# Attention from products of weights, one key and value block for all heads, and probabilities in two f32r parts

## The chip, the core and the metric

One core of a Trainium2 chip runs the kernel. The metric is the device time of one execution in microseconds. Engines: PE is TensorE (PEld its weight loads), DVE is VectorE, ACT is ScalarE, POOL is GpSimd, SP issues the DMAs. PSUM has eight banks of 512 f32 columns, here `ps[:, 0]` to `ps[:, 7]`.

Two number formats matter. f32 is full precision; a matmul on f32 operands stands in the trace as two records. f32r is a rounded f32 that goes through the array in one record. A value x that has to keep its precision on f32r matmuls is split into a rounded part and the rest, high = round(x) and low = x - high, and two matmuls add both into the same PSUM bank.

## What is computed

A chain of five blocks on two batches of 1024 image tokens with 64 features, to which 77 text tokens are added, so 1101 tokens a batch: a token mixer without softmax, attention with eight heads, a feed-forward block on half of the tokens, a convolution along the tokens, and a mixture of eight experts. The change is in the attention:

```python
q = (x @ Wq + bq).reshape(b, t, h, e)
k = (x @ Wk + bk).reshape(b, t, h, e)
v = (x @ Wv + bv).reshape(b, t, h, e)
scores = jnp.einsum('bihe,bjhe->bhij', q, k) / jnp.sqrt(jnp.asarray(e, jnp.float32))
scores = jnp.where(j >= i, -jnp.inf, scores)
scores = jnp.where(i == 0, 0.0, scores)
att = jax.nn.softmax(scores, axis=-1)
att = jnp.where(i == 0, 0.0, att)
out = jnp.einsum('bhij,bjhe->bihe', att, v).reshape(b, t, h * e)
return out @ Wu + bu
```

x is the layer-normed input; a token sees only the tokens ahead of it.

## The kernel before

**Layout.** Tokens are padded to 1152, nine blocks of 128. The chunks of query columns are 384 wide, three a batch. One *slot* is one batch of one head, sixteen slots in all; slot 0, then a loop of seven rounds with two slots each, then slot 15.

**A slot's steps.** `STEPS` has 18 entries (chunk c, key block j <= 3c+2). `scores` (L779) makes the transposed scores of a step in one of three banks with two f32r matmuls: L791 takes `qs` and `ks` (both hold high and low part on 64 partitions each), L792 takes `ql` and `kh`, whose 65th row subtracts the maximum of the query. L794 adds the mask on the diagonal. ACT takes exp into `pt` (L552). `weigh` (L797) multiplies `pt` with the values of the head `vs` in f32 (L807), LAG = 2 steps later, into bank 6 or 7, 65 rows, the last of them the sum of the probabilities. When a chunk is through, ACT copies it (L559), PE turns it back (L816) and DVE divides and adds it to `h` (`output`, L1210 to L1218).

**Side work.** While slot w runs, PE, ACT and DVE prepare slot w+1 through the two banks 4 and 5: `project` (L751) makes queries and keys of the head, ACT rounds them (L543), DVE makes the low parts (`low_part`, L1187 to L1189), `scores_for_max` (L760, L769) makes the scores once more and DVE takes their maximum (L1198), 15 reduces, two a step in steps 7 to 14 (`MAX_AT`). The negated maxima are turned (L777) and SP copies them as a row into `ql` (L342). POOL cuts the weights of the head and copies its keys and values (`slices`, `copy_keys`, `copy_values`).

**Ahead of the loop.** The token mixer makes 32 blocks; each goes PE, DVE (L1086), ACT (L495), then the low part on POOL (two of three, L392) or DVE (L1073), then PE. Behind the first batch PE makes the products of Wv and Wu. Then comes the split of the later weights (L508, L396), the layer norm, the turned and split input `US` (`turn`, `high`, `low`), and the side work of slot 0, between which `values` (L738) makes the values of all heads, 18 pairs of matmuls 512 columns wide.

Each engine runs its own instructions in order; semaphores tie them together. The order around the change is written out by hand in the `slot` function of each engine, with `PROJECT_AT`, `MAX_AT`, `COPY_AT` and `BACK_AT` for the steps.

Of the kernel before, what the change touches and what calls it, by code (L numbers as in the profile page):

```python
# [66 lines left out]
TORDER = (2, 3, 0, 1)  # L67
TPROJ = (2, 3, "v", 0, 1)
# [40 lines left out]
def early_fusion(nc, ins, out):  # L109
    ctx = ExitStack()  # L110
    with ctx:
# [14 lines left out]
        ones = sb("ones", [P, P])  # L126
        identb = sb("identb", [P, P], BF16)
# [13 lines left out]
        WPH = sb("WPH", [P, NH * D], F32R)  # L141
        WPL = sb("WPL", [P, NH * D], F32R)
# [1303 lines left out]
```

## Time and profile before

| | us |
|---|---|
| median of 3 runs | 688.09 (687.61 to 688.13) |
| profiled execution, its own time | 687.37 |
| its span, first to last instruction | 685.6 |
| first scores of slot 0 | 122.30 |
| first scores of slot 15 | 471.78 |
| end of the attention | about 491 |

How to read the rows: a row of the timeline has start, length, engine, line, operation, what it writes and reads, and in brackets how long the engine had been idle and who released it. Neighbours of one line are merged (x2, x3; the length is then that of all). A matmul's record begins when it is handed over, so that the start of the next one tells more than its length. A row of the stretches has the length, then busy time and count of PE, PEld, DVE, ACT and POOL, the granted clock, the DMA share and GB/s.

### The profile page before, as it was taken

How to read it: one execution, taken by the hardware profiler on the slowest of the kernel's cores; microseconds unless marked ns; L12 is line 12 of the kernel's file. 1: busy time of each engine (PE TensorE's matmuls, PEld its weight loads, DVE VectorE, ACT ScalarE, POOL GpSimd, SP SyncE). 2: the span in 40 equal slices, each digit the busy share in tenths (PEclk: the TensorE clock that was granted, in tenths of full speed). 3: DMA queues.
4: the chain of work that ended last, by engine and by line, in shares of the span. 5: the costliest groups of instructions: out<-in, count | busy, mean ns of one | idle time of the engine just before them, and what ended most of it. 6: DMA issues, size and time to landing. Idle time of an engine off the chain costs nothing.

```text
span 685.6 us, 11409 instructions
## 1 busy us (share of the span) xinstructions
PE 598.0 (87%) x3520; PEld 438.2 (64%) x3520; DVE 458.1 (67%) x941; ACT 300.9 (44%) x630; POOL 97.9 (14%) x126
## 2 busy tenths in 40 slices
PE   4999258899999999999999999989599367999996
PEld 3675235566666666666666666656355366999995
DVE  4968677666776676667666766675378646575746
ACT  2445244654455445544554565434463205232321
POOL 1719430110111001101110011070010000000000
PEclk9989558999999999999999999989889658999998
DMA  8900220000000000000000000000000000000000
GB/s 259 227 2 2 56 66 0 2 2 1 1 0 0 0 0 0 0 0 0 0 0 0 0 0 0 0 0 1 0 1 1 1 0 1 1 1 15 1 0 16
DMA packets 14699, 11.34 MB, mean 17 GB/s; under 512 B 12547, under 2 KB 13075, under 8 KB 14550
## 3 DMA queue, kind: packets, MB, share of 16 engines
q1 hardware_dynamic: 14678, 11.07, 6.3%
q8 instruction: 12, 0.20, 0.1%
q14 instruction: 9, 0.07, 0.0%
HBM read 10.43 MB, written 0.56 MB: 16 GB/s over the span
## 4 chain that ended last, share of the span: by engine, by line
PE 75%; DVE 10%; issue 5%; POOL 4%; ACT 4%; DMA 1%; SPq 0%; ACTq 0%; DVEq 0%; POOLq 0%
PE ps L807 23%; PE ps L985 9%; PE ps L769 8%; PE ps L791 6%; PE ps L792 6%; PE ps L647 6%; PE ps L648 5%; POOL ptl L392 4%; PE ps L956 2%; PE ps L771 2%; PE ps L794 1%; PE ps L729 1%; PE ps L816 1%; PE ps L942 1%; ACT pt L552 1%
## 5 line engine op out<-in xcount | busy, mean ns | idle before, releaser
L807 PE MATMUL ps<-pt,vs 128*65 128x384 f32 (+2 forms) x576 | 205.4, 439 | 7.5 <-ACT pt L552 7.3
L552 ACT ACTIVATE pt<-ps 128x384 f32<-128x384 f32 (+2 forms) x288 | 123.7, 436 | 156.6 <-PE ps L792 91.2
L1198 DVE TENSOR_REDUCE mpart<-ps 128x1 f32<-128x512 f32 (+3 forms) x240 | 123.7, 553 | 40.7 <-PE ps L769 29.6
L791 PE MATMUL ps<-qs,ks 128*128 128x384 f32 (+2 forms) x288 | 147.4, 512 | 1.8 <-DMA ql<-mrow 1.8
L792 PE MATMUL ps<-ql,kh 65*128 65x384 f32 (+2 forms) x288 | 91.7, 318 | 0.0
L769 PE MATMUL ps<-ks,qs 128*128 128x512 f32 (+3 forms) x240 | 79.1, 394 | 6.9 <-DVE ks L1189 3.7
L807 PEld LDWEIGHTS ps<-pt,vs 128*65 128x65 f32 x576 | 64.8, 141 | 19.5 <-issue 12.1
L791 PEld LDWEIGHTS ps<-qs,ks 128*128 128x128 f32 x288 | 55.4, 192 | 31.6 <-issue 15.2
L792 PEld LDWEIGHTS ps<-ql,kh 65*128 65x128 f32 x288 | 55.2, 192 | 20.2 <-issue 0.3
L985 PEld LDWEIGHTS ps<-ew,eh 128*128 128x128 f32 x576 | 65.8, 192 | 1.3
L985 PE MATMUL ps<-ew,eh 128*128 128x64 f32 x576 | 65.3, 274 | 0.0
L769 PEld LDWEIGHTS ps<-ks,qs 128*128 128x128 f32 x240 | 46.7, 195 | 22.9 <-DVE mpart L1198 14.8
L629 ACT ACTIVATE eh<-ps,cols 128x256 f32<-128x256 f32 x72 | 30.2, 470 | 60.2 <-PE ps L648 57.5
L1350 DVE TENSOR_SCALAR eh<-ps,cols 128x256 f32<-128x256 f32 x72 | 31.5, 479 | 36.0 <-PE ps L648 34.2
L431 POOL COPY vs<-VX 128x585 f32 x14 | 9.4, 674 | 248.3 <-PE ps L807 248.3
L647 PE MATMUL ps<-US,w_hi 128*128 (+3 forms) x161 | 42.0, 298 | 1.3 <-DVE US L1152 1.3
L1187 DVE CAST qs<-qs 64x384 fp32r<-64x384 f32 x48 | 17.0, 355 | 37.4 <-ACT ks L543 36.1
L729 PE MATMUL ps<-ident,UU 128*64 128x128 f32 x54 | 12.3, 410 | 32.9 <-DVE UU L1139 23.6
L648 PE MATMUL ps<-US,w_lo 128*128 (+3 forms) x161 | 40.0, 287 | 0.0
L392 POOL TENSOR_TENSOR ptl<-ptt,pth 128x512 fp32r<-128x512 f32 x21 | 30.8, 1487 | 32.8 <-ACT pth L495 32.7
L543 ACT ACTIVATE qs<-ps,cols 64x384 fp32r<-64x384 f32 x48 | 27.6, 576 | 16.6 <-PE ps L648 15.9
L1214 DVE RECIPROCAL rden<-ps 128x3 f32<-128x3 f32 x48 | 8.6, 180 | 38.4 <-PE ps L816 37.9
(184 smaller groups left out, 980.8 us busy)
## 6 DMA issues: line engine op xcount, KB each, us to landing
gam<-in_gammaT SPq DMA_DIRECT2D x8, 512.0 KB, 9.3
hank<-in_cpad SPq DMA_DIRECT2D x1, 2048.0 KB
w_raw<-in_w SPq DMA_DIRECT2D x2, 834.2 KB, 16.2
x_raw<-in_xT SPq DMA_DIRECT2D x4, 256.0 KB, 4.4
ew<-in_ew SPq DMA_DIRECT2D x1, 512.0 KB
out<-h SPq DMA_DIRECT2D x2, 256.0 KB
wvT<-in_wvT SPq DMA_DIRECT2D x2, 128.0 KB, 16.0
ql<-mrow SPq DMA_DIRECT2D x16, 4.5 KB
```

What stands on the lines that cost most here:

```text
L392: nc.gpsimd.tensor_tensor(ptl[:, m % TSLOTS], ptt[:, m % TSLOTS], pth[:, m % TSLOTS], ALU.subtract).then_inc(s_tpl[1], 1)
L552: nc.scalar.activation(pt[:, s % 6, lo:CW], ps[:, s % 3, lo:CW], ACT.Exp, scale=D ** -0.5).then_inc(s_ex, 1)
L629: ins_ = nc.scalar.activation(eh[:, e, m, :], ps[:, 4 + e % 4, 256 * m:256 * m + 256], ACT.Relu, bias=cols[:, C_EB1 + 2 * e + m:C_EB1 + 2 ...
L647: mm(dst, hi2, split, start=start, stop=False)
L648: return mm(dst, lo2, again, start=False, stop=stop)
L769: last = mm(bank[:, 0:z - a], qs[b][:, P * i:P * i + P], ks[b][:, a:z], start=True, stop=not diag)
L791: mm(dst, ks[b][:, js], qs[b][:, lo:z], start=True, stop=False)
L792: last = mm(dst, kh[b][:, js], ql[b][:, lo:z], start=False, stop=j < TPC * c)
L807: mm(ps[0:D + 1, 6 + o, lo:CW], vs[b][:, j, :], pt[:, s % 6, lo:CW], start=j == 0, stop=s == LAST[c]).then_inc(s_pv, 1)
L985: last = mm(ps[:, 2 * y + r, D * e:D * e + D], eh[:, e, m, P * r:P * r + P], ew2[:, m, e, :], start=False, stop=(e == NE - 1 and m == 1), ...
L1198: nc.vector.tensor_reduce(mpart[:, b, i, a // 512:a // 512 + 1], a_bank(b, NC + k)[:, 0:z - a], AX.X, ALU.max).then_inc(s_af, 1)
L1350: ins_ = ts(eh[:, e, k, :], ps[:, 4 + e % 4, 256 * k:256 * k + 256], cols[:, C_EB1 + 2 * e + k:C_EB1 + 2 * e + k + 1], 0.0, ALU.add, ALU.max)
```

## The change

**Products of weights.** For each head Wq and Wk are multiplied ahead of the attention (`turn_weights`, `both`, behind the token mixer's first batch), with the mean taken out and the biases as 64th row. The result `AH`, `AL` turns the layer-normed input into queries that are scored against the input itself, so that one block of keys `US` and one of values `VS` (high and low part side by side, 128 columns) serve all heads; Wv and Wu become `BX`, applied where a chunk is turned back. The values of all heads, `ks`, `kh`, `vs`, `VX` and POOL's copies fall away. DVE copies the head's `aw` once a slot.

**Probabilities in two parts.** `pt` is split into `ph` and `pl`, both f32r. ACT makes `ph` of 13 of the 18 steps by a second exp of the same bank, DVE the other 5 by a copy; POOL makes `pl` of all 18 (`low_pool`). `weigh` does two f32r matmuls.

**Order.** The last chunk ends at column 1104, not 1152. The side work is one list of 21 items (`SEQ`, `SEQ_AT`), about one a step; the maxima are finished chunk by chunk, so there are three turns and three DMAs a slot, and five maxima of the last chunk are made in the slot itself. LAG is 4.

PE, two steps of slot 0 side by side; before, L807 weighs, L791 and L792 score, L769 is the score for the maximum:

```order
L807 MATMUL ps<-pt,vs 65x384
L791 MATMUL ps<-qs,ks 128x384
L792 MATMUL ps<-ql,kh 128x384
L769 MATMUL ps<-ks,qs 128x512
L769 MATMUL ps<-ks,qs 128x128
L771 MATMUL ps<-mask_s,identb 128x128
L807 MATMUL ps<-pt,vs 65x256
```

After, L901 and L902 score, L874 is the score for the maximum, L926 and L931 weigh:

```order
L901 MATMUL ps<-qs,US 128x336
L902 MATMUL ps<-ql,US 128x336
L874 MATMUL ps<-US,qs 128x512
L926 MATMUL ps<-ph,VS 128x256
L931 MATMUL ps<-pl,VS 128x256
```

One f32 matmul of 65 rows has become two f32r matmuls of 128 rows, and one maximum stands between the steps where there were two.

DVE, the second half of slot 0 before:

```order
L1198 TENSOR_REDUCE mpart<-ps 128x1 x15
L1203 TENSOR_REDUCE mneg<-mpart 128x9
L1204 TENSOR_SCALAR mneg<-mneg 128x9
L1208 CAST mrow<-ps 9x128
L1214 RECIPROCAL rden<-ps 128x3
L1215 TENSOR_TENSOR onrm<-ps,rden 128x192
L1218 TENSOR_TENSOR h<-h,onrm 128x192
```

and steps 6 to 9 of slot 0 after (L1332 makes `ph`, L1304 the low part of the queries, L1353 adds to `h`):

```order
L1332 CAST ph<-pt 128x384
L1304 TENSOR_TENSOR ql<-ps,qs 128x384
L1312 TENSOR_REDUCE mpart<-ps 128x1 x2
L1349 RECIPROCAL rden<-ps 128x3
L1350 TENSOR_TENSOR onrm<-ps,rden 128x192
L1353 TENSOR_TENSOR h<-h,onrm 128x192
L1332 CAST ph<-pt 128x128
L1312 TENSOR_REDUCE mpart<-ps 128x1
L1317 TENSOR_REDUCE mneg<-mpart 128x3
```

The reduces no longer stand in a row; copies from SBUF to SBUF stand between them.

PE ahead of slot 0, before (WPH and WPL are the values of all heads):

```order
L769 MATMUL ps<-ks,qs 128x384
L771 MATMUL ps<-mask_s,identb 128x128
L647 MATMUL ps<-WPH,US 128x512
L648 MATMUL ps<-WPL,US 128x512
L769 MATMUL ps<-ks,qs 128x512
```

and after:

```order
L874 MATMUL ps<-US,qs 128x384
L877 MATMUL ps<-mask_s,identb 128x128
L874 MATMUL ps<-US,qs 128x512
L877 MATMUL ps<-mask_s,identb 128x128
L883 MATMUL ps<-ident,mneg 3x128
```

The pairs of the values are gone, and only ten of the fifteen maxima stand ahead of slot 0.

The core of the diff:

```diff
+HIGH_ACT = (0,1,2,3,4,6,7,9,10,12,13,15,16)
+LOW_DVE = ()
...
+            def low_pool(w, s):
+                c, j = STEPS[s]
+                lo, cw = max(P * j, CW * c) - CW * c, CHUNK[c][1] - CHUNK[c][0]
+                if s in HIGH_ACT:
+                    pool.wait_ge(s_ex, NS * w + s + 4)
                 else:
+                    pool.wait_ge(s_hi, len(HIGH_DVE) * w + upto(HIGH_DVE, s))
...
+                nc.gpsimd.tensor_tensor(pl[:, s % PSLOTS, lo:cw], pt[:, s % PSLOTS, lo:cw], ph[:, s % PSLOTS, lo:cw],
+                                        ALU.subtract).then_inc(s_lo[1], 1)
...
+            def without_mean():
+                pool.wait_ge(d_wv, 80)
+                pool.wait_ge(d_cols, 16)
+                nc.gpsimd.tensor_tensor(wvT[:, :, :, 0:D - 1], wvT[:, :, :, 0:D - 1],
+                                        wvT[:, :, :, D - 1:D].broadcast_to([D, NH, 2, D - 1]),
+                                        ALU.subtract).then_inc(s_wt, 1)
...
+                if m == TSLOTS:
+                    without_mean()
             pool.wait_ge(s_wh, 1)
-            nc.gpsimd.tensor_tensor(WL[:, O_Q:O_WR], WR[:, O_Q:O_WR], WH[:, O_Q:O_WR],
+            nc.gpsimd.tensor_tensor(WL[:, O_W1:O_WR], WR[:, O_W1:O_WR], WH[:, O_W1:O_WR],
...
+                last = nc.scalar.activation(pt[:, s % PSLOTS, lo:cw], ps[:, s % 3, lo:cw], ACT.Exp, scale=D ** -0.5)
+                if s in HIGH_ACT:
+                    last = nc.scalar.activation(ph[:, s % PSLOTS, lo:cw], ps[:, s % 3, lo:cw], ACT.Exp,
+                                                scale=D ** -0.5)
+                last.then_inc(s_ex, 1)
...
-                mm(ps[0:D + 1, 6 + o, lo:CW], vs[b][:, j, :], pt[:, s % 6, lo:CW], start=j == 0,
-                   stop=s == LAST[c]).then_inc(s_pv, 1)
...
+                mm(dst, both, ph[:, s % PSLOTS, lo:cw], start=first, stop=False)
...
+                    pe.wait_ge(s_lo[1], len(LOW_POOL) * w + upto(LOW_POOL, s))
+                mm(dst, both, pl[:, s % PSLOTS, lo:cw], start=False, stop=end).then_inc(s_pv, 1)
...
-                    last = nc.tensor.transpose(ps[:, 3, (D + 1) * r:(D + 1) * (r + 1)], ot[:, o, P * r:P * r + P],
-                                               ident[0:D + 1, 0:D + 1])
+                    last = mm(ps[:, 3, (D + 1) * r:(D + 1) * (r + 1)], ot[:, o, P * r:P * r + P],
+                              BX[:, bass.ds(hd, 1), :].rearrange("p o d -> p (o d)"),
+                              start=r == 0, stop=r == TPC - 1, skip_group_check=True)
...
+            def head_weights(b, hd):
+                nc.vector.tensor_copy(aw[:, b, 0], AH[:, bass.ds(hd, 1)].rearrange("p o i d -> p (o i) d")).then_inc(s_aw, 1)
+                nc.vector.tensor_copy(aw[:, b, 1], AL[:, bass.ds(hd, 1)].rearrange("p o i d -> p (o i) d")).then_inc(s_aw, 1)
...
+                tt(ql[to][:, cs], side(w, b, k)[:, 0:CW], qs[to][:, cs], ALU.subtract).then_inc(s_af, 1)
...
+            def high_part(w, s):
+                c, j = STEPS[s]
+                lo, cw = max(P * j, CW * c) - CW * c, CHUNK[c][1] - CHUNK[c][0]
+                dve.wait_ge(s_ex, NS * w + s + 4)
+                nc.vector.tensor_copy(ph[:, s % PSLOTS, lo:cw], pt[:, s % PSLOTS, lo:cw]).then_inc(s_hi, 1)
```

SP issues the blocks of Wq, Wk, Wv, bv and Wu (640 KB) ahead of the fourth of the eight blocks of gamma, where Wv and the rest stood behind all of them. POOL's `toep` and `b2p` work (L458 to L467), which stood behind its last copy of keys, stands behind its last `pl`.

## Rows read from the trace of the kernel before

**Rows 1.** The page's first part: busy us (share of the span), instructions.
```profile
PE 598.0 (87%) x3520; PEld 438.2 (64%) x3520; DVE 458.1 (67%) x941; ACT 300.9 (44%) x630; POOL 97.9 (14%) x126
```

**Rows 2.** Stretches: token blocks, ahead of slot 0, slots 0 to 14, slot 15.
```profile
20.00:36.00 16.00, 15.21 (x57) 10.26 (x56) 14.90 (x21) 9.70 (x16) 13.74 (x10) 1.00 0.87 170
...
96.50:122.30 25.80, 19.24 (x70) 12.84 (x70) 17.76 (x35) 12.23 (x21) 2.43 (x3) 0.79 0.00 1
122.30:471.80 349.50, 338.83 (x1809) 223.08 (x1809) 239.18 (x536) 180.78 (x403) 44.17 (x67) 0.99 0.00 0
471.80:491.00 19.20, 17.55 (x97) 11.79 (x95) 6.12 (x17) 9.58 (x23) 0.00 (x0) 1.00 0.00 0
```

**Rows 3.** Timeline of PE in a slot: weigh, scores, score for the maximum, mask.
```profile
161.93 0.81 PE L807 MATMUL ps<-pt,vs 128*65 128x384 f32 x2
162.28 0.63 PE L791 MATMUL ps<-qs,ks 128*128 128x384 f32 x1
162.75 0.34 PE L792 MATMUL ps<-ql,kh 65*128 65x384 f32 x1
162.93 0.22 PE L769 MATMUL ps<-ks,qs 128*128 128x128 f32 x1
...
168.34 0.28 PE L792 MATMUL ps<-ql,kh 65*128 65x256 f32 x1
168.46 0.23 PE L794 MATMUL ps<-mask_t,identb 128*128 128x128 bf16 x1
```

**Rows 4.** Chain that ended last, experts: start, us, f32 records of 64 columns.
```profile
603.61 7.09 PE ps L985 x64
```

**Rows 5.** Waits: engine, line, who was waited for, us in total, times, longest.
```profile
PEld ps L769 <- DVE mpart L1198: 14.8, 47, 3.0
```

**Rows 6.** Timeline of POOL and DVE, low parts of the token blocks.
```profile
25.99 3.00 POOL L392 TENSOR_TENSOR ptl<-ptt,pth 128x512 fp32r<-128x512 f32 x2 [0.19 <-ACT pth L495]
...
35.55 1.27 POOL L392 TENSOR_TENSOR ptl<-ptt,pth 128x512 fp32r<-128x512 f32 x1 [0.19 <-ACT pth L495]
...
26.55 1.29 DVE L1073 TENSOR_TENSOR ptl<-ptt,pth 128x512 fp32r<-128x512 f32 x1
```

**Rows 7.** Timeline: two long POOL instructions, their feeder on ACT, DVE beside them.
```profile
69.64 2.98 ACT L508 ACTIVATE w_hi<-w_raw 128x3336 fp32r<-128x3336 f32 x1
...
72.70 7.21 POOL L396 TENSOR_TENSOR w_lo<-w_raw,w_hi 128x3336 fp32r<-128x3336 f32 x1 [4.62 <-ACT w_hi L508]
...
74.24 5.95 DVE L1099 TENSOR_SCALAR h<-sq,cols 128x512 f32<-128x512 f32 x1
...
450.31 3.60 POOL L458 COPY toep<-hank 128x4096 f32<-128x4096 f32 x1 [0.31 <-POOL kh L424]
...
450.89 3.23 DVE L1218 TENSOR_TENSOR h<-h,onrm 128x192 f32<-128x192 f32 x1
```

**Rows 8.** Groups of DVE from 146 to 192 us: count, busy us, mean ns, idle before.
```profile
L1189 DVE SCALAR_TENSOR_TENSOR ks<-ps,cols,ks 64x384 fp32r<-64x384 f32 x6 | 3.7, 622 | 0.1
L1188 DVE SCALAR_TENSOR_TENSOR ql<-ps,cols,qs 64x384 fp32r<-64x384 f32 x6 | 3.7, 609 | 0.1
L1187 DVE CAST qs<-qs 64x384 fp32r<-64x384 f32 x7 | 2.5, 354 | 6.3 <-ACT ks L543 6.1
L1218 DVE TENSOR_TENSOR h<-h,onrm 128x192 f32<-128x192 f32 x6 | 2.2, 370 | 0.2
```

**Rows 9.** Groups of ACT in the same stretch: the widest and narrowest exp.
```profile
L552 ACT ACTIVATE pt<-ps 128x384 f32<-128x384 f32 x25 | 12.0, 489 | 13.1 <-PE ps L792 11.0 <-PE ps L794 2.0
...
L552 ACT ACTIVATE pt<-ps 128x128 f32<-128x128 f32 x6 | 1.6, 274 | 3.4 <-PE ps L794 3.4
```

**Rows 10.** Timeline: low parts of the input, first projection, first scores of slot 0.
```profile
92.83 1.48 DVE L1152 TENSOR_TENSOR US<-ps,US 64x384 fp32r<-64x384 f32 x3
...
96.55 0.66 PE L647 MATMUL ps<-US,wqk_h 128*128 128x384 f32 x1 [0.92 <-DVEq L1173]
...
122.30 0.45 PE L791 MATMUL ps<-qs,ks 128*128 128x384 f32 x1 [1.75 <-DMA ql<-mrow]
```

More of the change, by code:

```diff
@@ new lines, with place @@
+NQ = len(SEQ)
+SEQ_AT = {0: (0, 1), 1: (2,), 2: (3,), 3: (4,), 4: (5,), 5: (6, 7), 6: (8,), 7: (9,), 8: (10,), 9: (11,),
+          10: (12, 13), 11: (14,), 12: (15,), 13: (16,), 14: (17,), 15: (18, 19), 16: (20,)}
+EARLY = [k for k in range(NQ) if SEQ[k][2]]
+FINAL = [k for k in range(NQ) if not SEQ[k][2]]
+def place(w, k):
+    if isinstance(w, int) and w < 0:
+        return EARLY.index(k)
+    if isinstance(w, int) and w == 2 * NH - 1:
+        return NQ * w + len(EARLY) + FINAL.index(k)
+    return NQ * w + len(EARLY) + k
@@ L106, with upto @@
+LAG = 4
+COPY_AT = [x + LAG for x in LAST]
+BACK_AT = [x + LAG + 2 for x in LAST]
+EARLY_LN = 8
+WHOLE = ()
+HIGH_ACT = (0,1,2,3,4,6,7,9,10,12,13,15,16)
+LOW_DVE = ()
+HIGH_DVE = tuple(s for s in range(NS) if s not in WHOLE and s not in HIGH_ACT)
+LOW_POOL = tuple(s for s in range(NS) if s not in WHOLE and s not in LOW_DVE)
+PSLOTS = 6
+HEADW = 2
+def upto(steps, s):
+    return sum(x <= s for x in steps)
 GATE_BANKS = (3, 0, 1, 2, 7)
@@ L730, in turn, with keys @@
                     last.then_inc(s_tr, 1)
+            def keys(b):
+                pe.wait_ge(s_vs, b + 1)
+                for c in range(NC):
+                    bank = (0, 1, 2, 3, 6, 7)[NC * b + c]
+                    for t in range(TPC):
+                        last = mm(ps[:, bank, P * t:P * t + P], VS[:, b * NT + TPC * c + t].rearrange("p i d -> p (i d)"),
+                                  identr[:], start=t == 0, stop=t == TPC - 1, skip_group_check=True)
+                    last.then_inc(s_utr, 1)
@@ new lines, in scores_for_max @@
+            def scores_for_max(w, b, k):
+                _, n, ahead = SEQ[k]
+                to = b ^ ahead
+                i, a, z = SMAX[n]
+                bank = side(w, b, k)
+                dw = z - P * i
+                last = mm(bank[:, 0:z - a], qs[to][:, P * i:P * i + P], US[:, to * SP_ + a:to * SP_ + z],
+                          start=True, stop=dw <= 0)
+                if dw > 0:
+                    last = mm(bank[:, z - a - dw:z - a], identb[:], mask_s[:, 0:dw], start=False, stop=True)
+                last.then_inc(s_a, 1)
@@ L1235, in slot @@
                             output(w - 1, 1 - b, c)
-                    if not follow and s == max(x - NS for x in BACK_AT):
+                    if not follow and s == BACK_AT[NC - 1] - NS:
                         link(nc.vector.tensor_copy(h[0:1, 0, :], alone[:, 0]))
```

607 lines of the change are left out of this document (317 added, 290 removed).

## The prediction

> **What bounds the kernel now.** The page first: PE is busy for 87% of the span, DVE for 67%, POOL for 14% [rows 1]. The stretches then say where the time lies: slots 0 to 14 take 349.5 us, half of the span, 23.3 us a slot, at a granted clock of 0.99 (the 2.4 GHz level), with PE recorded busy for 338.8 of it, DVE for 239.2 (15.9 a slot), ACT for 180.8 (12.1) and POOL for 44.2 (2.9) [rows 2]. Since records of matmuls overlap, I price PE by starts. From L807 at 161.93 to L792 at 162.75 lie one f32 matmul and one f32r matmul of 384 columns, 0.82 us; the f32r one of 384 columns behind it (162.75 to 162.93) takes 0.17 to 0.18, so the f32 one takes 0.65, four times as much [rows 3]. Narrow f32r matmuls (128 to 256 columns) take about 0.12 (168.34 to 168.46) [rows 3]. With 0.165 for 384, columns/2.4 GHz between, and 0.055 for a mask, a slot's list before adds up to: scores 5.4, weighing 9.7, masks 1.0, maxima 2.7, projections 1.0, turns 1.2, together 20.9 us. The slot takes 23.3, so 10% is lost to waits, most of them for DVE, which takes two maxima a step (14.8 us of such waits in all [rows 5]). PE bounds the slots, and weighing in f32 is nearly half of its work.
>
> **The change: PE in a slot.** Two f32r matmuls for one f32 matmul: 36 of them over 2 x 5328 columns instead of 4 x 5760, 9.7 to 5.1 us. Scores go to 5.1 (the chunk cut at 1104). The turn back is now an f32 matmul of 65 columns in two records; a record of 64 columns takes 7.09/64 = 0.111 us [rows 4], so nine cost 2.0 instead of 1.1. Three turns instead of one, +0.24. Sum 17.2 us, 3.7 less.
>
> **POOL in a slot.** Its copies go; 18 subtractions come, 5328 columns. Price from two rows of the same operation: 512 columns 1.27 us, 3336 columns 7.21, hence 2.10 ns a column and 0.20 each [rows 6, 7]. 5328 x 2.10 + 18 x 0.20 = 14.8 us. It is no longer idle: a full step costs it 0.9 to 1.0 us, as much as PE.
>
> **ACT in a slot.** 31 exps of 300 columns on average and six copies or roundings. Exps are between 0.27 and 0.49 [rows 9], about 0.42 each, copies at most 0.49: at most 16 us, and records overlap. Below PE, so the second exp is hidden by PE; without that cover it would cost its 5.5 us.
>
> **DVE in a slot.** From 15.9: three triples of L1187 to L1189 go, 3 x (0.35 + 0.61 + 0.62) = -4.7; three low parts over 128 partitions come, 3 x 0.61 = +1.8; five copies into `ph` and two of weights, at most 0.35 each and mostly narrower, +2.1; three more small reduces and casts, +0.6 [rows 2, 8]. Sum 15.7. But this sum is made with POOL idle.
>
> **POOL and DVE together.** An operation of DVE that reads SBUF twice, or copies SBUF to SBUF, does not run beside a POOL instruction. L1099 took 5.95 us beside the 7.21 us of L396, L1218 3.23 beside L458 (3.60), against 0.37 otherwise [rows 7, 8]. In the token blocks DVE's L1073 began inside a POOL subtraction and took 1.29, and the POOL pair took 3.00 instead of 2 x 1.27: each waited for the other [rows 6]. After the change there are ten such DVE operations a slot: five copies, two weights, three additions to `h`. Each costs POOL up to the 0.45 us of [rows 6], by width about 0.16: POOL 14.8 + 1.6 = 16.4. Each waits on DVE for the rest of a POOL instruction, between 0 (POOL idle) and 1.0 us (a whole one); with POOL busy for 80% of the slot the mean is 0.8 x 0.5 = 0.4. DVE: 15.7 + 4.0 = 19.7.
>
> The Trainium skill, page SBUF — State Buffer, section Who interferes with whom, says that whoever starts first holds the shared ports for its whole instruction and the other is fully blocked. On DVE's side the trace agrees (3.23 beside 3.60); on POOL's side the rule gives more: ten whole DVE operations at about 0.36 would make POOL 14.8 + 3.6 = 18.4 where the row gives 16.4, still under DVE's 19.7. The page GPSIMD Engine Reference, section Engine selection, speaks against the change itself: elementwise work on two inputs belongs on VectorE, GpSimd being about twice as slow. Priced by rows, 18 subtractions at 0.37 to 0.61 [rows 8] would add 7 to 11 us to DVE's 15.7 and pass PE by far, so here POOL is the better place in spite of the rule.
>
> So PE stands at 17.2, POOL at 16.4, DVE at 19.7 (bounds 15.7 and 25.7). One side item a step now meets two banks, where two did before, so I do not add the 10% again in full. I take **20.1 us a slot**: 15 x (20.1 - 23.3) = **-48**.
>
> **The other stages**, each against the profiled 687.37:
> - Token blocks. POOL was busy 13.7 of 16 us there [rows 2], and gets the mean of Wv: 1008 columns x 2.10 + 0.2 = 2.3, and five tiny copies with a semaphore turn each, about 0.3: +3.8. The products between the two batches replace as many others; the BX product waits for the first batch's `h`: +0.5 (0 to 1.5). The added matmuls and ACT copies fit into the blocks while PE waits for POOL; if not, the eight f32 matmuls of 128 columns cost 8 x 0.21 = 1.7 us. The 640 KB moved ahead of gamma 3 are 3.8 us at the 170 GB/s of [rows 2]; the waits show no row in which gamma is waited for, so 0, at worst +4.
> - Split of weights: 2312 columns instead of 3336, POOL 5.1 instead of 7.2 and ACT 2.1 instead of 3.0 ahead of it. L1099 waited for the end of just this [rows 7]: -3.1. Further clears: +0.7.
> - Ahead of slot 0. 25.75 us from the first projection to the first scores [rows 10]. The 18 pairs of values go, and 5 of 15 maxima. What is left: three projections, each to ACT (0.49) and DVE (0.49 to 0.55 by L1152 [rows 10]), some 4 us; ten maxima and two turns, 6 us. -15.5 (12 to 17). Turning the input costs about what the split of it did.
> - Slot 15 takes 19.2 now [rows 2]; it has no projections and five maxima, POOL's 16.4 bound it, and four steps drain: -2.2.
> - Behind it POOL's 3.60 us copy [rows 7] and the `b2p` work now start when DVE adds the last chunk and centres it: +3 (1 to 6).
>
> Sum: 4.3 - 3.1 + 0.7 - 15.5 - 48 - 2.2 + 3 = -60.8. 687.37 - 60.8 = 626.6; the median stands 0.7 above the profiled execution, so **627 us**.
>
> **The rivals.**
> - *PE alone bounds* (0.22). If POOL runs idle often enough that DVE rarely meets it, the slot is PE's 17.2 and a few tenths of waits, 17.6 to 18.8: 15 x 1.9 = 28 less, about **600**. For it: POOL's work is shorter than PE's, so it catches up, and a copy into `ph` comes just when POOL waits for it. Against: in the token blocks such pairs met in every turn [rows 6].
> - *DVE and POOL bound harder* (0.23). With the full 10% of waits on top of 19.7, and PE waiting for both a low part and a side bank, a slot is 21 to 23, about **655**.
> - *Slower* (0.07), the shared port in full: every one of the 18 POOL instructions loses 0.45 us (16.4 + 18 x 0.45 - 1.6 = 22.9), and each of the ten DVE operations waits for a whole POOL instruction, 15.7 + 10 x 1.0 = 25.7 a slot. Then 15 x 2.4 = +36 against the -12.8 of the other stages: **711**. It decides from 23.3 + 12.8/15 = 24.2 us a slot on. For it: L1099 and L1218, which waited nearly the whole instruction [rows 7]. Against: an operation comes into the middle of a POOL instruction of 1 us, not to its start.
> - *The two halves are not cheaper* (in the 0.23 above): if the two weight loads, not the columns, set the pace of f32r matmuls, weighing would save less. The 0.17 us of 384 columns with a load in front of each [rows 3] speaks against it. Nor do I expect the granted clock to fall: with PE waiting for POOL in the token blocks it was 1.00 [rows 2].
>
> **How the numbers follow.** The forecast, a slot of 19 to 21 us, 611 to 641, has 0.45; PE alone 0.22, the harder bound 0.23, slower 0.07, and 0.03 for less than 590 or a slot between. The range reaches from a slot of 18 (595.5; with the early stages at their better bound a little below) to one of 22.5 (663, and 5 for gamma and the tail): 595 to 668. The measurement tells 0.2% (1.4 us) from no change. Faster 0.91, same 0.02, slower 0.07.
>
> **What would show it.** Slots: the distance between the first scores of two slots, 20 us. DVE: copies and additions to `h` with means well above 0.35, some near 1 us; POOL busy for 15 to 17 us a slot, its subtraction of 384 columns at 1.0 alone and up to 1.4 beside DVE. PE: waits for POOL's `pl` and DVE's maxima, clock near 1.00, weighing at 0.17 a matmul. First scores at about 109. The prediction is wrong if PE's clock falls in the slots, if PE's list does not add up to 17.2, or if the three bounds add rather than overlap.

## The result, and the profile after

The changed kernel takes **668.4 us** (median of 4 runs, 665.4 to 672.4) where the kernel before takes 688.0 beside it: a ratio of 0.972, 95% interval 0.966 to 0.978. The forecast was 627, 595 to 668. The sign is right; the gain is 20 us where 61 were forecast, and the time lies just above the range. The times of one kernel scatter by up to 10 us (685.5 to 695.6 for the kernel before, beside the runs below), and the granted clock of the stages behind the attention scatters with them; so slots are compared by their distance in the trace. One execution of e2 (669.7 us) and two of the kernel before (697.6 and 697.7) fell into a slower state and are left out of the ranges; e2's trace is of that execution, with a granted clock of 1.00 in its slots 1 to 14.

The first part of the page of the changed kernel, busy time, share of the span and instructions, and the granted clock by slices (the first part before: [rows 1]):

```profile
span 663.7 us, 12806 instructions
...
PE 547.2 (82%) x3676; PEld 467.1 (70%) x3676; DVE 442.6 (67%) x997; ACT 317.1 (48%) x782; POOL 291.3 (44%) x360
...
PEclk9997755999999999999999999998689558999998
```

POOL has gone from 14% to 44%, DVE is where it was, and PE is busy for 547 us instead of nearly 600. The stretches, cut at the first scores of a slot (first PE, PEld, DVE, ACT, POOL busy with counts, then the granted clock). Before: slots 0 to 13, and slot 14:

```profile
122.30:443.55 321.25, 313.95 (x1690) 206.80 (x1690) 220.09 (x500) 168.68 (x376) 31.63 (x55) 1.00 0.00 0
443.55:471.78 28.23, 24.86 (x121) 16.25 (x120) 19.09 (x36) 12.10 (x27) 12.54 (x12) 0.88 0.00 0
```

After: slots 0 to 13, slot 14, slot 15 up to the last addition to `h`, the stretch up to the experts, the experts:

```profile
112.42:418.71 306.29, 273.38 (x1836) 235.60 (x1836) 210.24 (x557) 187.81 (x517) 200.14 (x251) 0.99 0.00 1
418.71:440.62 21.91, 19.54 (x134) 16.89 (x133) 15.09 (x40) 13.43 (x38) 14.37 (x19) 1.00 0.00 0
440.62:464.86 24.24, 20.36 (x123) 16.52 (x121) 13.60 (x30) 13.09 (x37) 19.06 (x22) 0.91 0.00 1
464.86:558.84 93.98, 63.93 (x444) 46.84 (x445) 64.27 (x142) 33.12 (x61) 10.70 (x11) 0.70 0.00 1
558.84:663.70 104.86, 98.00 (x849) 96.36 (x847) 63.68 (x118) 27.10 (x65) 0.00 (x0) 0.98 0.03 6
```

Set against each other, in us, with the forecast's terms:

| stretch | before | after | change | forecast |
|---|---|---|---|---|
| up to the first scores | 122.30 | 112.42 | -9.9 | -13.6 |
| slots 0 to 13 | 321.25 | 306.29 | -15.0 | -48 for slots 0 to 14 |
| slot 14 | 28.23 | 21.91 | -6.3 | (in the -48) |
| slot 15, to the last addition to `h` | 19.2 | 24.2 | +5.0 | -2.2 |
| behind it | 194.6 | 198.8 | +4.2 | +3 |
| sum | 685.6 | 663.7 | -21.9 | -60.8 |

By these terms 38.9 us of the forecast gain are missing: 26.7 in slots 0 to 14, 7.2 in slot 15, 3.7 ahead of the slots, 1.2 behind them.

Two things stand out. A slot of the loop lasts 21.9 us after, again and again, and PE, the engine with most work, is recorded busy for 19.5 of it, DVE for 15.1, POOL for 14.4. And the kernel before had one slot of 28.2 among slots of 23.0: slot 14. The line of PE there, in the kernel before:

```profile
455.94 0.69 PE L769 MATMUL ps<-ks,qs 128*128 128x384 f32 x1 [2.87 <-DVE mpart L1198]
```

That is where POOL's L458 held up DVE's L1218 [rows 7]: PE waited 2.9 us for a maximum queued behind it, and then ran for some 6 us at a granted clock of 0.50 (1.2 GHz). My 23.3 us a slot was a mean over 14 slots of 23.0 and this one. After the change L458's successor (L520) stands behind slot 15, so slot 14 got 6.3 us shorter once, and a regular slot only 1.1.

What ends the waits in the slots after (window of four slots; engine, line, who was waited for, us in total, times, longest):

```profile
PE ps L726 <- DVE ql L1304: 4.2, 4, 1.1
PE ps L874 <- DVE mpart L1312: 3.4, 5, 0.7
PE ps L883 <- DVE mneg L1317: 1.8, 4, 0.5
PE ps L874 <- DVE ql L1304: 0.7, 4, 0.2
POOL pl L505 <- DVE ph L1332: 25.1, 21, 3.2
```

PE's waits are 10.1 us in these 88 us, some 2.5 a slot, and all are for the two side banks. None is for POOL's `pl`; it is POOL that waits, for DVE's copies. One such wait, in order of time:

```profile
182.03 0.44 PE L726 MATMUL ps<-US,aw 128*128 128x384 f32 x1
...
182.58 0.51 ACT L629 ACTIVATE pt<-ps 128x384 f32<-128x384 f32 x1
182.95 0.52 ACT L631 ACTIVATE ph<-ps 128x384 fp32r<-128x384 f32 x1
183.32 0.53 ACT L621 ACTIVATE qs<-ps 128x384 fp32r<-128x384 f32 x1
...
183.88 0.56 DVE L1304 TENSOR_TENSOR ql<-ps,qs 128x384 fp32r<-128x384 f32 x1 [1.57 <-ACT qs L621]
184.50 0.44 PE L726 MATMUL ps<-US,aw 128*128 128x384 f32 x1 [1.06 <-DVE ql L1304]
```

A projection is in its bank at about 182.6. ACT first does the two exps of the step and rounds it (L621) only from 183.32; DVE takes the low part; then the bank is free, and the next projection has waited 1.06 us for it. This gave **theory A**: the slot is PE's own list, longer than I priced it, plus the ring of the two side banks (PE, then ACT and DVE or DVE alone, then PE again). **Theory B** is the prediction's: POOL's subtractions and the ports that it shares with DVE hold the slot.

### The profile page after: what moved, and what is told of

It is laid out like the page before. It is cut to its first block, busy times and chain, and to the rows that moved or that the text cites. A ratio compares the mean times of both kernels' runs of the same rounds, so it can differ in the third digit from the quotient of the medians.

```text
span 663.7 us, 12806 instructions
## 1 busy us (share of the span) xinstructions
PE 547.2 (82%) x3676; PEld 467.1 (70%) x3676; DVE 442.6 (67%) x997; ACT 317.1 (48%) x782; POOL 291.3 (44%) x360
## 4 chain that ended last, share of the span: by engine, by line
PE 59%; DVE 19%; issue 8%; ACT 6%; POOL 5%; DMA 1%; ACTq 0%; DVEq 0%; SPq 0%; POOLq 0%
PE ps L1092 10%; PE ps L874 7%; PE ps L726 6%; PE ps L926 5%; PE ps L931 5%; PE ps L939 5%; PE ps L727 4%; POOL ptl L472 4%; PE ps L901 4%; PE ps L902 4%; DVE mpart L1312 3%; DVE ql L1304 3%; ACT qs L621 2%; PE ps L1063 2%; DVE h L1353 2%
## 5 line engine op out<-in xcount | busy, mean ns | idle before, releaser
L505 POOL TENSOR_TENSOR pl<-pt,ph 128x336 fp32r<-128x336 f32 (+5 forms) x288 | 229.9, 820 | 139.6 <-DVE ph L1332 91.3
L629 ACT ACTIVATE pt<-ps 128x336 f32<-128x336 f32 (+5 forms) x288 | 123.9, 430 | 122.4 <-PE ps L905 72.5
L1312 DVE TENSOR_REDUCE mpart<-ps 128x1 f32<-128x512 f32 (+4 forms) x240 | 130.6, 551 | 36.5 <-PE ps L874 20.1
L874 PE MATMUL ps<-US,qs 128*128 128x512 f32 (+4 forms) x240 | 91.2, 393 | 15.9 <-DVE mpart L1312 12.4
L926 PE MATMUL ps<-ph,VS 128*128 128x336 f32 (+5 forms) x288 | 100.3, 348 | 0.4 <-DVE ph L1332 0.3
L901 PE MATMUL ps<-qs,US 128*128 128x336 f32 (+5 forms) x288 | 93.7, 325 | 0.0
L931 PE MATMUL ps<-pl,VS 128*128 128x336 f32 (+5 forms) x288 | 90.1, 313 | 1.9 <-POOL pl L505 1.8
L631 ACT ACTIVATE ph<-ps 128x336 fp32r<-128x336 f32 (+4 forms) x208 | 90.5, 435 | 0.0
L902 PE MATMUL ps<-ql,US 128*128 128x336 f32 (+5 forms) x288 | 89.1, 310 | 0.0
L874 PEld LDWEIGHTS ps<-US,qs 128*128 128x128 f32 x240 | 46.0, 198 | 21.7 <-DVE mpart L1312 15.6
L931 PEld LDWEIGHTS ps<-pl,VS 128*128 128x128 f32 x288 | 55.0, 191 | 6.5 <-POOL pl L505 3.7
L926 PEld LDWEIGHTS ps<-ph,VS 128*128 128x128 f32 x288 | 56.4, 196 | 3.2 <-DVE ph L1332 0.9
L1304 DVE TENSOR_TENSOR ql<-ps,qs 128x384 fp32r<-128x384 f32 x48 | 26.8, 558 | 47.0 <-ACT qs L621 45.7
L902 PEld LDWEIGHTS ps<-ql,US 128*128 128x128 f32 x288 | 54.9, 191 | 0.1
L901 PEld LDWEIGHTS ps<-qs,US 128*128 128x128 f32 x288 | 55.0, 191 | 0.0
L726 PE MATMUL ps<-US,w_hi 128*128 (+3 forms) x161 | 43.2, 305 | 1.2 <-DVE US L1259 1.2
```

The costliest lines, as they stand in the source:

```text
L505: nc.gpsimd.tensor_tensor(pl[:, s % PSLOTS, lo:cw], pt[:, s % PSLOTS, lo:cw], ph[:, s % PSLOTS, lo:cw], ALU.subtract).then_inc(s_lo[1], 1)
L629: last = nc.scalar.activation(pt[:, s % PSLOTS, lo:cw], ps[:, s % 3, lo:cw], ACT.Exp, scale=D ** -0.5)
L631: last = nc.scalar.activation(ph[:, s % PSLOTS, lo:cw], ps[:, s % 3, lo:cw], ACT.Exp, scale=D ** -0.5)
L726: mm(dst, hi2, split, start=start, stop=False)
L874: last = mm(bank[:, 0:z - a], qs[to][:, P * i:P * i + P], US[:, to * SP_ + a:to * SP_ + z], start=True, stop=dw <= 0)
L901: mm(dst, key, qs[b][:, lo:z], start=True, stop=False)
```

## The experiments

A slot's length is the distance between the first scores of successive slots, the mean of slots 1 to 14; in the changed kernel it repeats within 0.05 us. The granted clock was 1.00 in every stretch of slots 1 to 14 that I read. PE's list is the sum of the distances from one matmul's start to the next, without the listed waits: 19.5 us a slot in the changed kernel, with 2.4 of waits.

**e1: rounding ahead of the exps.**

```diff
-                    exp(w, s)
                     for k in SEQ_AT.get(s, ()):
                         if SEQ[k][0] == "project" and follow:
                             rounding(w, b, k)
+                    exp(w, s)
```

> Edit: in a slot ACT rounds a projection (L621) ahead of the one or two exps of its step instead of behind them; the output is unchanged. Theory A (what holds the slot of 21.9 us over PE's own list of 19.6 is the ring of two side banks: projection, rounding on ACT, low part on DVE, and only then is the bank free): PE's waits for the low part, 4.2 us over four slots in front of L726, mostly go; a slot takes 20.8 to 21.2, the kernel 652 to 658. Theory B (POOL's subtractions and the ports it shares with DVE bind the slot): the exps, and with them POOL's work, come later and not sooner; 665 to 673.

655.8 us (654.5 to 656.8), ratio to before 0.953 (0.947 to 0.958); a slot of 21.17. The waits of its PE in four slots:

```profile
PE ps L874 <- DVE mpart L1312: 3.4, 5, 0.7
PE ps L883 <- DVE mneg L1317: 2.0, 4, 0.5
PE ps L726 <- DVE ql L1304: 1.8, 4, 0.5
```

The wait in front of L726 fell from 4.2 to 1.8 and the one for L1304 in front of L874 is gone, 3.1 in four slots, and the slot fell by 0.73. Three roundings of ACT a slot, each put ahead of the exps of its step, gave 12 us: theory A.

**e2: no low parts.** PE's second matmul of a step reads `ph` again, POOL does nothing in the slots.

```diff
-                mm(dst, both, pl[:, s % PSLOTS, lo:cw], start=False, stop=end).then_inc(s_pv, 1)
+                mm(dst, both, ph[:, s % PSLOTS, lo:cw], start=False, stop=end).then_inc(s_pv, 1)
...
-            if LOW_POOL:
+            if False:
```

> Leaves out POOL's 18 subtractions of every slot: PE's second matmul of a step reads ph again instead of pl, so that PE's work is the same and POOL is idle through all slots. Theory A (PE's list and the ring of two side banks): a slot of 21.9 goes to 21.4 to 21.9, and only the last slot, which drains behind POOL, gains 3 to 4 us; the kernel about 660. Theory B (POOL and the shared ports bind): the slot falls to PE's list of 19.6, and the kernel to about 632.

661.3 us (659.5 to 663.5), ratio 0.959 (0.953 to 0.965). A slot lasts 21.90 us, to a hundredth what it lasted with POOL at work. The longest waits of PE in four slots:

```profile
PE ps L726 <- DVE ql L1300: 4.6, 4, 1.1
PE ps L874 <- DVE mpart L1308: 2.7, 4, 0.7
```

Slot 15, from its first scores to the last addition to `h`, with POOL's busy time in the last column but three:

```profile
447.45:466.53 19.08, 17.26 (x123) 15.58 (x121) 10.92 (x30) 12.87 (x37) 0.00 (x0) 1.00 0.00 1
```

That ends theory B for slots 0 to 14: taking POOL away altogether, with its ports, does not shorten them. The ports do show: DVE is busy 14.6 us a slot here and 15.1 in the changed kernel, because there its copy of 80 columns takes 0.55 us instead of 0.20 and one copy of head weights 0.31 instead of 0.22; both begin inside a POOL subtraction. But PE's listed waits are the same with and without it, 2.4 and 2.5 us a slot. Slot 15 is another matter, 19.1 instead of 24.2.

**e3: no masks.** The 18 matmuls with `mask_s` and `mask_t` of a slot are left out.

> Leaves out the 18 mask matmuls of every slot (nine in the scores, nine in the maxima), so nothing is causal. By the prediction's price, 0.055 us for a mask, PE's list falls by 1.0 us a slot, to 18.6. Theory A says the list was priced too low because a mask of 128 columns does not cover the weight load of the matmul behind it, which then starts 0.24 instead of 0.15 us before its successor: 18 times 0.055 and 0.09, the list falls by 2.6, to about 17.0 us, and the matmuls that stood behind masks start 0.15 to 0.17 apart. Of the time a part may be taken back by the waits for the side banks: a slot of 19.5 to 21, the kernel 630 to 650. If masks cost only their own start, 650 or more.

653.9 us (652.8 to 662.0), a slot of 21.17. PE's list, summed from start to start without the waits, fell by 1.4 us a slot (to 18.1), between the two prices; the waits for side banks rose from 2.4 to 3.1 and took half of it back. With the waits in the way this could not settle the price of a mask; e12 asks again without them.

**e4: weighing in f32,** all else of the change kept.

```diff
-WHOLE = ()
+WHOLE = tuple(range(18))
...
-HIGH_ACT = (0,1,2,3,4,6,7,9,10,12,13,15,16)
+HIGH_ACT = ()
```

> Weighs in f32 in all 18 steps, with no parts of the probabilities: no second exp, no ph, no pl; all else of the change stays. By the prediction's list weighing goes back from 5.1 to 9.0 to 9.7 us a slot. If the two halves are what brings the gain, the slot is PE's 19.6 - 6.0 + 9.0 to 9.7 = 22.6 to 23.3 and some waits, the kernel 685 to 700. If f32r in two halves is not cheaper (their weight loads or the waits for them eat it), a slot stays near 22 and the kernel within 660 to 672.

694.3 us, ratio to before 1.006 (1.002 to 1.010), a slot of 23.36. So the two halves are worth 1.46 us a slot, some 23 us in all, and without them the change brings nothing: its regular slot is then longer than the 23.0 of before. The halves shorten PE's list by 3.6 us (23.1 to 19.5; 4.6 were forecast for weighing), but 2.1 of that come back as waits for the side banks, which with f32 were only 0.3 a slot.

**e5: side items on other steps,** on top of e1.

```diff
-SEQ_AT = {0: (0, 1), 1: (2,), 2: (3,), 3: (4,), 4: (5,), 5: (6, 7), 6: (8,), 7: (9,), 8: (10,), 9: (11,),
-          10: (12, 13), 11: (14,), 12: (15,), 13: (16,), 14: (17,), 15: (18, 19), 16: (20,)}
+SEQ_AT = {0: (0,), 1: (1,), 2: (2,), 3: (3,), 4: (4, 5), 5: (6,), 6: (7,), 7: (8,), 8: (9,), 9: (10,), 10: (11,),
+          11: (12,), 12: (13, 14), 13: (15,), 14: (16,), 15: (17,), 16: (18, 19), 17: (20,)}
...
-                    if follow and s == 3:
+                    if follow and s == 2:
```

> On top of the rounding ahead of the exps (slot 21.17): the 21 side items of a slot are given other steps, so that a turn of a maximum stands a step behind the reduce that it waits for and no two wide maxima share a step; the two copies of head weights come one step earlier. The same instructions, the output unchanged. Theory A (the rest over PE's list of 19.55 us is the ring of two side banks, 1.5 us a slot in front of L874, L726 and L883): waits of about 0.7 us a slot go, a slot of 20.3 to 20.8, the kernel 644 to 651. Rival (the waits only move, since two banks with about 1.1 us from matmul to release cannot serve 21 items faster): 21.0 to 21.3, the kernel 653 to 658.

A slot of 20.58 us; 652.0 us (644.9 to 652.2). The slot is theory A's. The time stands just above its 644 to 651: in the profiled execution, 652.0, the experts began at a granted clock of 0.66 (rows at the end).

**e6: maxima over 64 columns,** on top of e1.

```diff
-side(w, b, k)[:, 0:z - a], AX.X,
+side(w, b, k)[:, 0:min(z - a, 64)], AX.X,
```

> On top of the rounding ahead of the exps: DVE reduces only the first 64 columns of every block of maxima instead of up to 512 (PE still computes all of them), so the offset of the softmax is not the maximum; a bank is held 0.15 to 0.2 us by DVE instead of up to 0.69. Theory A (ring of two side banks): the waits of L874 and most of L883 go, a slot is PE's 19.55 and some 0.5, 19.8 to 20.3, and the stretch from the first projection to the first scores, 12.7 us, falls by 2 to 4; the kernel 634 to 645. If something else than the banks holds the slot (ACT's exps, POOL), it stays at 21.0 to 21.2 and the kernel above 650.

640.0 us (638.8 to 643.7), ratio 0.932 (0.927 to 0.937), a slot of 20.24, with the same matmuls. From the first projection to the first scores it takes 10.7 us instead of 12.7 (12.7 in e1 too): the ring sets that stretch as well.

**e7: low parts of slot 15 on DVE.** POOL stops after step 8 of slot 15 and holds its copy of `toep` until DVE has done steps 9 to 17. The kernels of e7 and e8 contain the edit of e1 as well, which their expectations overlook: they are to be read against e1's 655.8, slot 15 24.3, not against the 668.

```diff
+TAIL = 9
...
-                    low_pool(2 * NH - 1, s)
+                    if s < TAIL:
+                        low_pool(2 * NH - 1, s)
+                pool.wait_ge(s_lo[0], NS - TAIL)
...
-                if s in LOW_DVE:
+                if s in LOW_DVE or (isinstance(w, int) and w == 2 * NH - 1 and s >= TAIL):
```

> Only the last slot differs from the changed kernel: the low parts of its steps 9 to 17 are DVE's work instead of POOL's, and POOL's copy of toep is held until they are done. The output is unchanged. The last slot takes 24.2 us from its first scores to the last addition to h, and took 19.1 with POOL's subtractions left out. If it is the rate of POOL (0.9 to 1.0 us for a step, and 0.9 for DVE's copies beside it) that it drains at, the last slot takes 19.5 to 21.5 and the kernel 663 to 666 where the changed kernel has 668; if it is the chain of exps, weighing and turning back, 23.5 to 24.5 and no difference.

653.7 us (652.2 to 660.2), 2 less than e1. Slot 15 takes 22.46 instead of 24.28, a miss on both theories. The last steps of slot 15, first of the changed kernel, then of e7:

```profile
449.96 0.45 PE L926 MATMUL ps<-ph,VS 128*128 128x384 f32 x1 [0.26 <-DVE ph L1332]
451.14 0.44 PE L931 MATMUL ps<-pl,VS 128*128 128x384 f32 x1 [0.73 <-POOL pl L505]
...
459.41 0.42 PE L931 MATMUL ps<-pl,VS 128*128 128x336 f32 x1 [0.65 <-POOL pl L505]
460.27 0.43 PE L931 MATMUL ps<-pl,VS 128*128 128x336 f32 x1 [0.29 <-POOL pl L505]
```

```profile
447.44 1.21 DVE L1347 TENSOR_TENSOR pl<-pt,ph 128x336 fp32r<-128x336 f32 x3
...
449.11 3.60 POOL L523 COPY toep<-hank 128x4096 f32<-128x4096 f32 x1 [5.73 <-DVE pl L1347]
...
451.47 1.45 DVE L1358 TENSOR_TENSOR h<-h,onrm 128x192 f32<-128x192 f32 x1
```

In slot 15 PE has no projections and runs up to POOL; there, and there alone, it is recorded waiting for `pl`. With DVE the drain is shorter, but the copy of `toep` then meets the last addition to `h`, which takes 1.45 us instead of 0.67 in e1 and 0.42 in the changed kernel.

**e8: copy of `toep` ahead of slot 0** (the three lines from `pool.wait_ge(d_late, ...)` on move in front of `if LOW_POOL:`), on top of e1.

> Only POOL's copy of toep (L520, 3.6 us) is moved, from behind the last slot to ahead of slot 0, where POOL is idle for 20 us. The output is unchanged. The stretch from the last addition to h to the end took 194.6 us before and takes 198.8 now. If the copy behind the last slot is what was added there (it stands before the b2p work and the addition to h, and DVE's L1219 and L1242 wait beside POOL), that stretch goes back to 195 to 196 and the kernel gains 2.5 to 4, 664 to 666. If it is hidden behind DVE's and PE's work, as the centring, there is no difference; if it meets DVE ahead of slot 0, first scores come up to 3 us later.

657.0 us (655.7 to 657.3), 1 more than e1. Behind slot 15 it takes 196.1 us where e1 takes 196.9; the first scores come at 115.5 instead of 113.5. By these two traces the copy costs under 1 us where it stands, not the 2.5 to 4 expected, and 2 where I put it: no gain. So what the +4.2 behind slot 15 is made of stays open. Nor can one trace settle it: with the same code behind slot 15 that stretch took 198.8 us in the changed kernel, 196.9 in e1, 197.7 in e6 and 203.8 in e5. The stretch up to the experts has a granted clock of 0.70 after and 0.75 before, and DVE's L1219 takes 1.06 us beside POOL where its counterpart took 0.17; neither was tried alone.

**e9: the version that should beat both,** e1, e5 and e7 together.

> The version that should beat both: rounding ahead of the exps, the side items on other steps, and the low parts of steps 9 to 17 of the last slot on DVE (POOL's copy of toep held until then). The output is unchanged. From the parts measured one by one: slots of 20.55 us, the last slot 22.5 instead of 24.3; 642 to 645 where the closing stage runs at full clock early, 649 to 651 where it does not.

643.8 us (642.4 to 644.2, and once 651.8), ratio to before 0.938 (0.934 to 0.942): 44 us faster than before and 25 faster than the changed kernel, with the same arithmetic.

**e10: everything that holds a side bank short,** e5 and e6 together.

> Rounding ahead of the exps, side items on other steps, and DVE reduces only 64 columns of a block of maxima (the offset of the softmax is not the maximum): everything that holds a side bank is made short. Theory A (PE's own list is 19.55 us a slot, not the 17.2 of the prediction): a slot of 19.5 to 19.9, waits of PE under 0.3 us a slot. If the list is the predicted 17.2 and the rest was waits that the profile does not show, a slot of 17.2 to 19.0. The kernel 628 to 634 in the first case (some 7 us more with a late clock in the closing stage), under 625 in the second.

621.4 us (618.2 to 626.8), ratio 0.902 (0.898 to 0.905), a slot of 19.0. One slot:

```profile
130.94:149.90 18.96, 18.72 (x135) 16.77 (x133) 11.32 (x42) 13.43 (x37) 14.31 (x19) 1.00 0.01 2
```

The waits of PE that are left in four slots and a half:

```profile
PE ps L883 <- DVE mneg L1317: 0.9, 4, 0.2
```

The slot is a miss of theory A's 19.5 to 19.9 and lies at the upper end of the other range: the list on which theory A rested held waits that are not listed. PE's list is 18.7 to 18.8 us, and the prediction's 17.2 is too low by 1.5. Where the other 0.8 of the 19.5 went, the rows of the changed kernel show:

```profile
174.66 0.23 PE L905 MATMUL ps<-mask_t,identb 128*128 128x128 bf16 x1
174.70 0.47 PE L874 MATMUL ps<-US,qs 128*128 128x512 f32 x1
...
175.64 0.23 PE L905 MATMUL ps<-mask_t,identb 128*128 128x128 bf16 x1
176.58 0.44 PE L874 MATMUL ps<-US,qs 128*128 128x384 f32 x1 [0.71 <-DVE mpart L1312]
```

A matmul that need not wait starts 0.04 us after the mask; one that waits starts 0.94 after it, of which 0.71 are listed, because a wait is counted only from the end of the record in front. Four such waits a slot hide about 0.2 us each. The waits of the changed kernel are thus 3.2 us a slot rather than 2.4.

**e11: all copies into `ph` on DVE,** the changed kernel with `HIGH_ACT = ()`.

> Changed kernel with one table empty: no second exp on ACT, so that all 18 copies of a slot into ph are DVE's instead of five (13 more, about 0.33 us each). The output is unchanged. By the prediction's price of the shared ports (0.35 for a copy and 0.4 of wait for POOL) DVE goes from 15.1 busy to 24.9 and the slot to 24 to 26, the kernel above 700. If copies hardly meet POOL, because POOL waits for just these copies, DVE goes to 19.4 to 20, the rounding on ACT is no longer queued behind two exps, and only DVE's order delays the side banks: a slot of 21.3 to 22.5, the kernel 658 to 675.

693.4 us, ratio 1.006 (1.003 to 1.009), a slot of 23.23: between the two. DVE's copies and additions to `h`, and POOL's subtractions, over the slots (duration in ns, minimum, median, maximum), first in the changed kernel, then here:

```profile
L1332 DVE CAST ph<-pt x75: 226/335/554, 121.3 to 440.7; 128x336 fp32r<-128x336 f32 x30, 128x384 fp32r<-128x384 f32 x15, 128x128 fp32r<-128x128 f32 x15, 128x80 fp32r<-128x80 f32 x15
...
L1353 DVE TENSOR_TENSOR h<-h,onrm x44: 357/358/360, 124.9 to 437.9; 128x192 f32<-128x192 f32 x44
...
L505 POOL TENSOR_TENSOR pl<-pt,ph x269: 354/907/1020, 114.6 to 440.6; 128x384 fp32r<-128x384 f32 x45, 128x336 fp32r<-128x336 f32 x45, 128x128 fp32r<-128x128 f32 x30, 128x208 fp32r<-128x208 f32 x15
```

```profile
L1332 DVE CAST ph<-pt x253: 188/360/1021, 116.8 to 440.9; 128x384 fp32r<-128x384 f32 x43, 128x336 fp32r<-128x336 f32 x42, 128x128 fp32r<-128x128 f32 x28, 128x208 fp32r<-128x208 f32 x14
...
L1353 DVE TENSOR_TENSOR h<-h,onrm x41: 357/710/936, 126.8 to 435.6; 128x192 f32<-128x192 f32 x41
...
L505 POOL TENSOR_TENSOR pl<-pt,ph x252: 354/907/1093, 117.3 to 440.1; 128x384 fp32r<-128x384 f32 x42, 128x336 fp32r<-128x336 f32 x42, 128x128 fp32r<-128x128 f32 x28, 128x208 fp32r<-128x208 f32 x14
```

In the changed kernel not one of 44 additions to `h` was held up, and none overlaps a POOL subtraction in the trace; the copies of 336 and 384 columns took 0.32 to 0.36 us, and only the copy of 80 columns, one a slot, was held up (0.55). With 13 more copies half of the additions wait 0.35 or more and some copies reach 1.02. POOL's median is the same. The lock is there, then, but it is paid where DVE comes while POOL is at work: in the changed kernel 60 of the 75 copies overlap no POOL subtraction in the trace, here 72 of 253. DVE is busy 20.7 of these 23.2 us, and the side banks wait behind it. The second exp on ACT is better than a copy on DVE: 1.3 us a slot.

**e12: e10 without masks.**

> The kernel whose side banks are all short (slot 18.98, PE waits 0.2 us a slot) with the 18 mask matmuls of a slot left out, so nothing is causal; the offset of the softmax is not the maximum either. It asks what a narrow matmul costs PE where nothing else is waited for. By the prediction's price (0.055 us for a mask, nothing behind it) a slot falls by 1.0, to 18.0. By the rows of the changed kernel the mask itself takes 0.04, and the matmul behind it starts 0.24 to 0.26 us before its successor instead of 0.15 to 0.17: 18 times 0.13, 16.7, or up to 17.4 where a score of 128 columns now stands in the place of the mask and is too short as well. Below 17 POOL's 14.8 and ACT's 16 us may hold the slot instead.

610.4 us (607.6 to 614.2), a slot of 18.3, 0.7 less. The list fell by 1.3 us, to 17.5, and waits of 0.75 for the turns of the maxima came in its place. More than the 1.0 of my price and less than the 1.6 to 2.3 of the rows: where a mask is gone, a score of 128 or 80 columns is now the narrow predecessor. The rows on it, from the changed kernel (PE and its weight loads, PEld):

```profile
194.41 0.31 PE L926 MATMUL ps<-ph,VS 128*128 128x336 f32 x1
194.56 0.31 PE L931 MATMUL ps<-pl,VS 128*128 128x336 f32 x1
...
195.14 0.23 PE L877 MATMUL ps<-mask_s,identb 128*128 128x128 bf16 x1
195.14 0.20 PEld L926 LDWEIGHTS ps<-ph,VS 128*128 128x128 f32 x1
195.18 0.40 PE L926 MATMUL ps<-ph,VS 128*128 128x336 f32 x1
195.27 0.19 PEld L931 LDWEIGHTS ps<-pl,VS 128*128 128x128 f32 x1
195.42 0.32 PE L931 MATMUL ps<-pl,VS 128*128 128x336 f32 x1
```

Behind a matmul of 512 columns (L874 at 194.18), L926 of 336 columns is followed after 0.15 us (194.41 to 194.56). Behind a mask, 0.04 us after it, the same matmul is followed after 0.24 (195.18 to 195.42), and its weight load, begun with the mask at 195.14, lets the next load begin only at 195.27. All 29 matmuls of L926 with 336 or 384 columns that follow a mask in four slots show 0.23 to 0.26, those that follow a wide one 0.15 to 0.18. In e12 those that follow a score of 128 columns show 0.20 to 0.23: half of the loss stays there, one reason why the list fell by less than the rows promised. The Trainium skill, page TensorE: Matmul & The Clock Gate, section Back-to-back issue gap, says that the spacing of matmuls is set by the matmul and by its weight load together. The trace agrees: 0.09 us more behind a mask or a turn, 0.05 more behind an f32r score of 128 columns. That it is the load, and not something else about a narrow neighbour, is read from the rows; no run varies the load alone.

## Why the prediction was wrong

**The slot, the term of -48, failed.** It gave 20.1 us, and 21.9 came: 26.7 of the 38.9 us that are missing.

- *The base.* 23.3 was a mean over a stretch with one slot of 28.2 in it. The regular slot was 23.0. I had the cause in hand [rows 7] and did not set it against the clock of the stretch, 0.99 where slots alone show 1.00. In the sum this cost nothing, since 15 x 23.3 is the measured stretch; but a part of the gain that came, 5.2 us, is the copy that left slot 14, once, and a regular slot gained only 1.1.
- *PE's list, 17.2.* It is 18.7 (e10). The price of a matmul came from wide ones behind wide ones, 0.17 [rows 3], and masks stood at 0.055 with nothing behind them. Weighing, priced at 5.1, takes 6.0 a slot in the changed kernel, the maxima with their projections 0.9 more than priced; the turn back was priced 0.25 too high. The 20.9 found for the kernel before was low as well: counted from start to start, its regular slot is 22.5 us of list and 0.5 of listed waits, all for ACT's exps. The 10% that I put down to waits for DVE was mostly list; the 14.8 us of [rows 5] are waits of weight loads (PEld), while PE was recorded busy for 314.0 of 321.3 us.
- *"I do not add the 10% again in full".* This is the step that cost most. The waits for the side banks are 2.4 us a slot as listed, 3.2 with the hidden ones, not a few tenths. As PE's own list shrank, the same ring of two banks, with ACT's rounding now in it behind two exps, became the pace. e1, e5 and e6 shorten three links of it and each gains; e4 shows that it took back 2.1 of 3.6 us.

**DVE with 4.0 us of port waits, 19.7, as the bound: wrong.** DVE takes 15.1 (priced 15.7 without waits), POOL 14.4 (priced 14.8 without losses); both sums were right before the lock was added. In the slots of the loop two of the ten DVE operations waited, 0.35 and 0.09 us, 0.44 a slot in place of 4.0, and the 0.45 for a loss of POOL did not occur (L1353 at 357 to 360 ns, L505 at 1020 at most). The mean wait of 0.4 took the two engines as meeting by chance; in the slots POOL mostly waits for just these copies. The Trainium skill, page SBUF — State Buffer, section Who interferes with whom, gives a full block for a whole instruction. The slot 15 of e7 (1.45 us) and the additions in e11 (up to 0.94 us) agree; the slots of the changed kernel hardly come to it. That 20.1 lies between PE's list and the truth is chance.

**The other stages.** To the first scores -9.9 instead of -13.6: `h` was complete 0.9 us later than before (+1.2 forecast from the token blocks and the split), but POOL's clears then held up DVE:

```profile
82.13 1.06 POOL L485 MEMSET VF<- 128x1152 f32 x1
82.19 1.08 DVE L1265 CAST wr_hi<-wr_rep 128x128 fp32r<-128x128 f32 x1
```

The first projection stands at 99.69, 3.1 later than in [rows 10], where 1.9 were forecast, and from it to the first scores 12.7 us go by instead of 10, at a granted clock of 0.50 where the kernel before shows 0.79 [rows 2], and with the same ring (e6). Slot 15: +5.0 instead of -2.2. That POOL bounds it was right in kind, but its waits there were not counted: of the 24.2 us its subtractions take 15.5, its waits for DVE and ACT 5.0 (2.67 for DVE's copies once), and 3.8 pass from its last low part to the last addition. e2's 19.1 is what the slot takes without POOL, itself above the 17.0 forecast. Behind slot 15 +4.2, forecast +3 with bounds of 1 and 6; its parts stay open (e8). The clock in the slots: as forecast.

**The rivals.** *PE alone* had the right argument, that a copy comes just when POOL waits for it, and a list too short. *Bound harder*, 21 to 23 us a slot, had the right slot and the wrong cause: in slots 0 to 14 PE waits for a side bank, and never for POOL's `pl`. *Slower*: its price of 0.45 for every subtraction was not paid. *Halves not cheaper*: they are (e4), though the weight loads do count, behind narrow matmuls.

## What to carry to other kernels

A matmul is priced by what stands in front of it: behind a mask or a turn add 0.09 us, behind an f32r score of 128 columns 0.05 (as measured here, for 336 and 384 columns). When the busiest engine's list is cut, follow each bank that it shares from fill to release, through every engine's queue, before taking the saving as time; here three roundings a slot, each queued on ACT behind the exps of its step, were 12 us. And look for the one long slot in a mean over many.

## What was not expected of the hardware

- An f32r matmul of 336 columns took 0.15 us from start to start behind a wide one, 0.24 behind a mask of 128 columns (bf16) and 0.20 behind an f32r score of 128 columns.
- A POOL that reads SBUF for 14.4 of 21.9 us cost DVE 0.44 us a slot (44 additions between 357 and 360 ns) and the slot nothing: with POOL idle it was 21.9 as well.
- In the kernel before, the slot in which one DVE instruction took 3.2 us beside POOL was 5.2 us longer than its neighbours: PE waited 2.9 us, and the granted clock was 0.73 in the 5 us around the wait and 0.58 in the 5 us behind it, 1.00 before and after:

```profile
453.00:458.00 5.00, 2.13 (x8) 1.15 (x7) 4.07 (x8) 0.28 (x1) 4.58 (x7) 0.73 0.00 0
458.00:463.00 5.00, 5.00 (x19) 3.61 (x17) 2.06 (x5) 1.36 (x3) 3.39 (x4) 0.58 0.00 0
```

- The experts' stage began at full clock in some executions and at a lower one in others; these are its first 20 us in the changed kernel:

```profile
560.00:580.00 20.00, 20.00 (x176) 19.81 (x175) 12.40 (x31) 5.52 (x14) 0.00 (x0) 1.00 0.01 2
```

And in e5, with PE busy throughout in both, and 120 matmul records instead of 176:

```profile
540.00:560.00 20.00, 20.00 (x120) 19.81 (x120) 10.29 (x26) 3.58 (x9) 0.00 (x0) 0.66 0.00 1
```

What decides that was not tried.
